# Routed experts with copied weights as the stationary operand and values kept by feature

**Profiler page.** One profiled execution on the slowest core, in us unless ns is written; L12 is line 12 of the kernel. 1 busy time (PEld: TensorE's weight loads), 2 busy tenths in 40 slices (PEclk: granted clock), 3 DMA queues, 4 the chain that ended last, 5 costly groups with the idle time before them and its releaser, 6 DMA issues.

```text
span 716.5 us, 12740 instructions
## 1 busy us (share of the span) xinstructions
PE 658.1 (92%) x4387; PEld 579.1 (81%) x4387; DVE 482.8 (67%) x1243; ACT 253.1 (35%) x727; POOL 217.1 (30%) x272
## 2 busy tenths in 40 slices
PE   7599999879978999999987899999999996999997
PEld 6388988737766777777767899999999995888885
DVE  4867777544521666555558788787877875788885
ACT  1165655437233333333351233323333222233222
POOL 0522121130221312322105444544445445122121
PEclk9589999968589999999996999999999998999999
DMA  8970000021202111111130000000000000000000
GB/s 243 330 196 1 2 2 2 1 80 53 113 27 81 38 30 46 38 30 45 23 118 1 1 2 2 1 1 1 1 2 1 1 1 1 10 21 24 23 22 24
DMA packets 24468, 29.37 MB, mean 41 GB/s; under 512 B 4851, under 2 KB 22293, under 8 KB 23893
## 3 DMA queue, kind: packets, MB, share of 16 engines
q1 hardware_dynamic: 20421, 21.34, 9.7%
q0 software_dynamic: 1872, 5.11, 2.7%
q10 hardware_dynamic: 2112, 2.10, 0.9%
HBM read 24.35 MB, written 4.19 MB: 40 GB/s over the span
## 4 chain that ended last, share of the span: by engine, by line
PE 68%; DVE 5%; issue 4%; ACT 1%; POOL 1%; POOLq 0%; DVEq 0%; ACTq 0%
PE ps L1566 13%; PE ps L1738 11%; PE ps L1664 9%; PE ps L1642 8%; PE ps L1651 4%; PE ps L1559 4%; PE ps L1657 4%; PE ps L1520 3%; PE ps L1632 1%; PE ps L1528 1%; PE ps L1506 1%; PE ps L1449 1%; PE ps L1615 1%; PE ps L1746 1%; PE ps L1458 1%
## 5 line engine op out<-in xcount | busy, mean ns | idle before, releaser
L1566 PE MATMUL ps<-w,work 128*128 x468 | 120.4, 380 | 0.3 <-ACT work L694 0.3
L1033 DVE TENSOR_TENSOR work<-ps,b 128x256 f32<-128x256 f32 x117 | 49.6, 424 | 75.7 <-PE ps L1566 74.6
L1566 PEld LDWEIGHTS ps<-w,work 128*128 128x128 f32 x468 | 79.8, 190 | 6.7 <-issue 0.6
L1664 PE MATMUL ps<-krbd,rot 128*128 128x154 f32 x512 | 79.7, 300 | 0.0
L694 ACT ACTIVATE work<-ps 128x256 f32<-128x256 f32 x117 | 44.9, 384 | 94.2 <-PE ps L1559 94.2
L497 POOL DMA_INDIRECT lg_all<-xn_dram,tok_i x39 | 38.3, 983 | 122.2 <-PE ps L1559 89.9
L1664 PEld LDWEIGHTS ps<-krbd,rot 128*128 128x128 f32 x512 | 72.8, 195 | 0.1
L525 POOL TENSOR_TENSOR pc<-pc,pmax 128x616 f32<-128x616 f32 x32 | 38.9, 1217 | 56.7 <-DVE pmax L1157 56.7
L521 POOL TENSOR_TENSOR pc<-pc,psm 128x616 f32<-128x616 f32 x32 | 39.7, 1241 | 43.4 <-DVE psm L1165 43.4
L1642 PE MATMUL ps<-vw_hi,pcT_hi 128*128 128x256 f32 (+1 forms) x160 | 48.6, 304 | 0.0
L1642 PE MATMUL ps<-vw_lo,pcT_hi 128*128 128x256 f32 (+1 forms) x160 | 45.6, 285 | 0.0
(11 more groups left out here) (255 smaller groups left out, 1541.7 us busy)
## 6 DMA issues: line engine op xcount, KB each, us to landing
w<-in_L_ffn_w SPq DMA_DIRECT2D x6, 1024.0 KB
b<-in_L_ffn_b SPq DMA_DIRECT2D x3, 1024.0 KB, 4.8
x<-in_x ACTq DMA_DIRECT2D x4, 512.0 KB, 10.0
xn_dram<-payload SPq DMA_DIRECT2D x16, 128.0 KB, 1.7
we<-in_L_ffn_We SPq DMA_DIRECT2D x2, 1024.0 KB, 7.4
out<-y SPq DMA_DIRECT2D x16, 128.0 KB, 1.7
trig<-in_c_trig SPq DMA_DIRECT2D x1, 1024.0 KB, 11.3
b<-in_L_xattn_w_out SPq DMA_DIRECT2D x1, 1024.0 KB, 12.1
```

What stands on the lines that cost most here:

```text
L1033: nc.vector.tensor_tensor(h0[:, s], ps[:, s, D:2 * D], b0[:, l, bass.ds(e, 1), :].squeeze(1), ALU.add).then_inc(sB["l_sb"], 1)
L1566: last = nc.tensor.matmul(ps[:, s, D:2 * D], hT[:, s, m, :], w0[:, bass.ds(e, 1), l, m, :].squeeze(1), start=m == 0, stop=m == DK - 1)
L1664: last = nc.tensor.matmul(ps[:, g, 2 * LK * q:2 * LK * (q + 1)], rot[:, g, w, q, :], krbd[:, w, v].rearrange("p a k -> p (a k)"), start=Fa ...
```

**Timings so far.**

- median of 3 runs: 716.9 us
- profiled execution: 718.28 us, span 716.5 us
- mean granted TensorE clock: 0.938
- TensorE busy: 658.1 us (92%)
- VectorE busy: 482.8 us (67%)
- ScalarE busy: 253.1 us (35%)
- GpSimd busy: 217.1 us (30%)

**Reference program.**

```python
vals, idx = jax.lax.top_k(probs, K)                 # K = 2, E = 8
h = relu(einsum('bsd,edo->ebso', x, w1) + b1[:, None, None, :])
h = relu(einsum('ebso,eop->ebsp', h, w2) + b2[:, None, None, :])
y = relu(einsum('ebso,eop->ebsp', h, w3) + b3[:, None, None, :])
onehot = one_hot(idx, E)
w_tok = einsum('bske,bsk->bse', onehot, vals)
ind = onehot.max(axis=2)
v = einsum('ebso,bse->eo', y, w_tok)                # one vector of 256 per expert
out = einsum('bse,eo->bso', ind, v)
```

**Patch.** For each chunk VectorE copies the weights of the first two layers of its expert into a fixed buffer (`stage`) and their biases into a small one (`bst`). The matmuls of those layers take 128x128 blocks of the copy as the stationary operand and the values, by feature, as the moving one, so that their output is by feature too and is the next layer's input after one evacuation. ScalarE does that with bias and ReLU in one activation per half. The last layer is as before. Both biases are loaded as 32 rows of 128 and transposed once (`bT`), in place of two broadcast loads. A chunk's inputs are still transposed, now between last layers of the iteration before. The staged copies lie in the first two thirds of the buffer that held the broadcast biases.

```diff
+        bl = carve(P)[0:HIDDEN * E * DK]
+        stage = room[:, 0:NSTR * HIDDEN * DK * D].rearrange("p (s l k d) -> p s l k d", s=NSTR, l=HIDDEN, k=DK)
...
-        hT = w_(1).rearrange("p s (k q) -> p s k q", k=DK)
-        h0 = w_(2)
+        hx, h1, h2 = (w_(q).rearrange("p s (k q) -> p s k q", k=DK) for q in range(3))
...
# GpSimd, before a gather
-                    pool.wait_ge(sB["tp_ps"], NL * NSTR * (it - 1) + s + 1)
+                    pool.wait_ge(sB["tp_ps"], NSTR * (it - 1) + s + 1)
...
# ScalarE
+            copies(sC["kvc_ps"], 1, bT[:].rearrange("p l e m -> p (l e m)"), ps[:, 6, 0:HIDDEN * E * DK], sC["kvc_sb"])
...
-            def evac(it, k):
-                l, s = k // NSTR, k % NSTR
-                act.wait_ge(sB["tp_ps"], STEPS * it + k + 1)
-                nc.scalar.activation(hT[:, s], ps[:, s, 0:D].rearrange("p (k q) -> p k q", k=DK),
-                                     ACT.Relu if l else ACT.Copy).then_inc(sB["tp_sb"], 1)
+            def gathered_inputs(it, s):
+                act.wait_ge(sB["tp_ps"], NSTR * it + s + 1)
+                nc.scalar.activation(hx[:, s], ps[:, 3 + s, 0:D].rearrange("p (k q) -> p k q", k=DK), ACT.Copy).then_inc(sB["tp_sb"], 1)
+
+            def hidden(it, l, s):
+                act.wait_ge(sB["l_ps"], STEPS * it + NSTR * l + s + 1)
+                for m in range(DK):
+                    last = nc.scalar.activation((h1, h2)[l][:, s, m], ps[:, 3 * l + s, P * m:P * m + P], ACT.Relu, bias=bst[:, s, l, m:m + 1])
+                last.then_inc(sB["h_sb"], 1)
...
# VectorE
-            def add_bias(it, k, e):
-                l, s = k // NSTR, k % NSTR
-                dve.wait_ge(sB["l_ps"], STEPS * it + k + 1)
-                nc.vector.tensor_tensor(h0[:, s], ps[:, s, D:2 * D], b0[:, l, bass.ds(e, 1), :].squeeze(1), ALU.add).then_inc(sB["l_sb"], 1)
+            def stage_weights(it, s, e):
+                wait(dve, sB["h_sb"], HIDDEN * NSTR * (it - 1) + NSTR + s + 1)
+                nc.vector.tensor_copy(bst[:, s], bT[:, :, bass.ds(e, 1), :].squeeze(2))
+                nc.vector.tensor_copy(stage[:, s], w0[:, bass.ds(e, 1), 0:HIDDEN].squeeze(1)).then_inc(sB["staged"], 1)
+
+            def add_bias(it, s, e):
+                dve.wait_ge(sB["l_ps"], STEPS * it + HIDDEN * NSTR + s + 1)
+                wait(dve, sB["v_done"], NSTR * (it - 1) + s + 1)
+                nc.vector.tensor_tensor(y0[:, s], ps[:, s, D:2 * D], b0[:, HIDDEN, bass.ds(e, 1), :].squeeze(1), ALU.add).then_inc(sB["l_sb"], 1)
...
             def chunks(it, e):
+                e_next = []
+                if it < NIT - 1:
+                    e_next = [expert_of(it + 1, s) for s in range(NSTR)]
+                mask_part(it)
+                if it < NIT - 1:
+                    for s in range(NSTR):
+                        stage_weights(it + 1, s, e_next[s])
...
+                for s in range(NSTR):
+                    add_bias(it, s, e[s])
+                    if s:
+                        gather_sum(it, s - 1, e)
+                    weigh(it, s)
                 gather_sum(it, NSTR - 1, e)
                 return e_next
...
# TensorE
-            def transpose_step(it, k):
...
-                src = g0 if k < NSTR else h0
+            def transpose_inputs(it, s):
+                pe.wait_ge(gathered[s], 16 * (it + 1))
+                wait(pe, sB["h_sb"], HIDDEN * NSTR * (it - 1) + NSTR + s + 1)
+                for m in range(DK):
+                    last = nc.tensor.transpose(ps[:, 3 + s, P * m:P * m + P], g0[:, s, P * m:P * m + P], ident[:])
+                last.then_inc(sB["tp_ps"], 1)
+
+            def hidden_layer(it, l, s):
+                if l == 0:
+                    pe.wait_ge(sB["tp_sb"], NSTR * it + s + 1)
+                    pe.wait_ge(sB["staged"], NSTR * it + s + 1)
+                    wait(pe, sB["l_sb"], NSTR * (it - 1) + s + 1)
                 else:
-                    pe.wait_ge(sB["l_sb"], STEPS * it + k - NSTR + 1)
...
+                    pe.wait_ge(sB["h_sb"], HIDDEN * NSTR * it + NSTR * (l - 1) + s + 1)
                 for m in range(DK):
...
+                    for k in range(DK):
+                        last = nc.tensor.matmul(ps[:, 3 * l + s, P * m:P * m + P], stage[:, s, l, k, P * m:P * m + P], (hx, h1)[l][:, s, k, :],
+                                                start=k == 0, stop=k == DK - 1)
+                last.then_inc(sB["l_ps"], 1)
...
+            def last_layer(it, s, e):
+                pe.wait_ge(sB["h_sb"], HIDDEN * NSTR * it + NSTR * (HIDDEN - 1) + s + 1)
                 for m in range(DK):
-                    last = nc.tensor.matmul(ps[:, s, D:2 * D], hT[:, s, m, :], w0[:, bass.ds(e, 1), l, m, :].squeeze(1),
+                    last = nc.tensor.matmul(ps[:, s, D:2 * D], h2[:, s, m, :], w0[:, bass.ds(e, 1), HIDDEN, m, :].squeeze(1),
                                             start=m == 0, stop=m == DK - 1)
                 last.then_inc(sB["l_ps"], 1)
 
             def chunks(it, e):
                 e_next = None
...
+                for l in range(HIDDEN):
+                    for s in range(NSTR):
+                        hidden_layer(it, l, s)
+                    if l == 0 and it < NIT - 1:
                         e_next = experts_of(it + 1)
+                for s in range(NSTR):
+                    last_layer(it, s, e[s])
+                    if it < NIT - 1:
+                        transpose_inputs(it + 1, s)
                 return e_next
```

More of the change, by code:

```diff
@@ L31 @@
 STEPS = NL * NSTR
+HIDDEN = NL - 1
 RING = 4
@@ L36 @@
 NP2 = H // 2
-CW = 17
+CW = 19
 SCALE = float(np.float32(1.0) / np.float32(np.sqrt(np.float32(2 * RD))))
@@ L107, in build @@
         ctxT = sb("ctxT", [P, DK, B, LK])
+        bT = sb("bT", [P, HIDDEN, E, DK])
+        bst = sb("bst", [P, NSTR, HIDDEN, DK])
         early = ExitStack()
@@ L294, in build @@
         w0_in = sem("w0_in")
-        b0_in = [sem(f"b0_in{l}") for l in range(NL)]
+        b0_in = sem("b0_in")
         const_set = sem("const_set")
@@ L303, in build @@
             "const rstd xn_ready xT_ps xT_sb lg_ps lg_sb chain gexp pT_ps ind_ps ind_sb rank_ps payload rowhot rowhot_used "
-            "tok_ready route_ready tp_ps tp_sb l_ps l_sb y_ready v_ps v_sb v_done vsum_zero o_ps x2_ready stats aggr").split()}
+            "tok_ready route_ready tp_ps tp_sb l_ps h_sb staged l_sb y_ready v_ps v_sb v_done vsum_zero o_ps x2_ready stats aggr").split()}
         stored = [sem(f"b_stored{r}") for r in range(RING)]
@@ L379, in _ @@
                 sp.dma_start(dst, io[n]).then_inc(c_w, 16)
+            for l, n in enumerate(("L0_ffn_b1", "L0_ffn_b2")):
+                sp.dma_start(bl[E * DK * l:E * DK * (l + 1)], io[n].rearrange("e (m p) -> (e m) p", p=P)).then_inc(c_w, 16)
             sp.dma_start(wout, io["L1_xattn_w_out"].rearrange("(q p) n -> p q n", p=P)).then_inc(c_w, 16)
@@ L397, in _ @@
                 sp.dma_start(io["xn_dram"][P * (TPB * b + j):P * (TPB * b + j + 1), :], xng[:, n % RING, :]).then_inc(stored[n % RING], 16)
[L399 to L409, removed]
+            sp.wait_ge(sC["vw_ps"], 2 * NJ)
+            sp.dma_start(b0[:, HIDDEN], io["L0_ffn_b3"].partition_broadcast(P)).then_inc(b0_in, 16)
+            sp.wait_ge(sB["l_ps"], NL * NCH)
             for k in range(DK):
@@ L688, in _ @@
             evac_values(1)
-            def evac(it, k):
-                l, s = k // NSTR, k % NSTR
-                act.wait_ge(sB["tp_ps"], STEPS * it + k + 1)
-                nc.scalar.activation(hT[:, s], ps[:, s, 0:D].rearrange("p (k q) -> p k q", k=DK),
-                                     ACT.Relu if l else ACT.Copy).then_inc(sB["tp_sb"], 1)
-            def chunks(it):
-                for k in range(STEPS):
-                    evac(it, k)
-            for it in range(NIT):
-                chunks(it)
+            def gathered_inputs(it, s):
[7 more added lines that the diff above has]
+            for s in range(NSTR):
+                gathered_inputs(0, s)
+            for it in range(NIT):
+                for l in range(HIDDEN):
+                    for s in range(NSTR):
+                        hidden(it, l, s)
+                if it < NIT - 1:
+                    for s in range(NSTR):
+                        gathered_inputs(it + 1, s)
             act.wait_ge(sB["ind_ps"], 1)
@@ L708, in _ @@
             nc.scalar.activation(v0_hi[:], ps[0:E, 5, 0:D], ACT.Copy).then_inc(sB["v_sb"], 1)
-            act.wait_ge(sB["l_sb"], NL * NCH)
+            act.wait_ge(sB["l_ps"], NL * NCH)
             act.wait_ge(c_w, CW * 16)
@@ L1028, in expert_of @@
                 return nc.vector.value_load(ce_i[0:1, bass.ds(NSTR * it + s, 1)], min_val=0, max_val=E - 1)
-            def add_bias(it, k, e):
-                l, s = k // NSTR, k % NSTR
-                dve.wait_ge(sB["l_ps"], STEPS * it + k + 1)
-                nc.vector.tensor_tensor(h0[:, s], ps[:, s, D:2 * D], b0[:, l, bass.ds(e, 1), :].squeeze(1), ALU.add).then_inc(sB["l_sb"], 1)
+            def stage_weights(it, s, e):
```

(46 more changed lines are left out.)

**After the run.** New time over old: 0.9646, so faster.

The changed kernel takes 692.0 us (median of 4 runs, 689.7 to 693.5) against 717.2 us for the kernel before in the same comparison: a ratio of 0.9646, with a 95% interval of 0.9611 to 0.968. The forecast was 699.5 us with a range from 692 to 708; the direction was right, the gain was 25 us instead of 17. Applied to the 716.9 us that the forecast started from, the ratio gives 691.5 us, just under the range.

The account below looks back on a forecast made before the run. The prediction took TensorE to bound the expert stage. From 716.9 us it took off 19 us for shorter iterations and added 2 us once, for about 699.5 us, 8 times in 10 between 692 and 708.

Parts of the forecast that it names:

- the stall it carried over: Expert stage: TensorE stands some 0.6 us an iteration at reading the next experts and waiting for VectorE, kept unchanged.
- a hidden layer of eight records: First two layers on TensorE: eight matmul records of 128 columns should stay at about 0.87 us a layer.
- The step that failed: Expert stage: an iteration is 9 x 0.87 + 3 x 0.22 + 0.6 = 9.1 us, 13 of them 118 us instead of 137.
- The first parts: TensorE's work in an iteration: nine layers of 0.87 us and three transpose pairs of 0.22 us.
- The one-off cost: Start of the expert stage: first staging, one more transpose and an earlier evacuation cost perhaps 2 us once.
- TensorE bounds the stage: Expert stage, 226.4 to 363.4 us: TensorE sets its 137 us, 10.5 us for each of 13 iterations.
- the price of the transposes: TensorE in the expert stage: dropping six of nine transpose pairs saves 6 x 0.217 = 1.3 us per iteration.
- Staging on VectorE: VectorE, per chunk: copying 1,024 elements takes 0.65 us, with the biases 0.8 us; VectorE just keeps up.
- the two activations that evacuate a hidden layer: ScalarE, after each hidden layer: some 0.7 us as an estimate, hidden behind two other chunks.
- The feared way to slower: VectorE: copies of 1.22 us delay the biases that free PSUM banks; iteration 10.9 us, kernel 720 us; slower 0.05.

**Why the prediction was wrong: the stall it carried over was no longer there.**

**Main cause of the 25 us.** Two things make up nearly all of it, both in the expert stage, which shrank from 137.0 to 111.7 us: TensorE has fewer transposes to do, and it no longer stands still. The transposes between the layers are gone: 156 transposes put back into the changed kernel, waiting for nothing, lengthened its stage by 16.5 us. TensorE's read of the next experts no longer stops the array: with that read left out of the kernel before, its stage fell by 7.3 us. The remaining waits for VectorE, through which the first two layers no longer pass, are gone too: with one sum moved behind the next bias in the kernel before, its stage fell by another 1.5 us (by single traces; the times of these two runs overlap). On the other side a hidden layer of eight records takes about 0.895 us, as its evacuations start at 297.06, 297.96 and 298.85 us, where the old one took 0.868 us: 78 layers x 0.027 = 2.1 us lost. Together that is 23.2 of the 25.3 us. Of the other 2.1 us some 1.6 us are, as an estimate, three waits for VectorE that were still left with the sum moved (0.77 to 0.78 us of the weight loads each; one matmul starts 0.75 us after the one before it there, instead of 0.22) and that the changed kernel's trace does not have; no run took them out by themselves. The last half microsecond is open.

**The step that failed.** The prediction counted an iteration as nine layers, three pairs of transposes and 0.6 us of standing at the read and waiting for VectorE, 9.1 us in all. The first parts were nearly right (8.6 us instead of 8.5). The 0.6 us, carried over unchanged, did not remain: three iterations in a row took 8.62 us each, and TensorE was busy for all 112.8 us of the stage. Over 13 iterations the term is 7.8 us, about the whole distance between the forecast gain of 17.4 us and the measured 25.2 us. In the kernel before, the read alone accounts for 7.3 us of the stage.

**Why the stall was there, and why it went.** The read is as long as before, about 1.7 us on TensorE's instruction queue (1.6 to 1.8 us over the iterations of either kernel). In the traces the array works on during the read with the matmuls that were queued ahead of it, and no later one starts until the read has ended. In the kernel before, each layer's matmuls had to wait for the evacuation of their own transposes, so the queue was held close to the array. In one iteration that evacuation ended at 303.96 us, the read began at 304.2 us, the array had work until about 305.3 us, and the read ended at 305.9 us. In the changed kernel the three chunks of the first layer need inputs that were transposed between the last layers of the iteration before (the last was evacuated at 296.56 us) and the PSUM bank that VectorE's last bias frees:

```profile
296.28 0.41 DVE L1046 TENSOR_TENSOR work<-ps,b 128x256 f32<-128x256 f32 x1
```

That bias ended at 296.69 us and was the last to be waited for. The read began at 296.9 us, about 0.9 us after the first of the three chunks, with work queued until about 298.65 us (three chunks of 0.895 us from 295.97 us); it ended at about 298.5 us. The other iterations of the two traces agree: when the read began, the array had 1.0 to 1.1 us of queued work in all 12 iterations before and 1.65 to 1.9 us in all 12 after. With the read done twice in the changed kernel, 12 waits of 19.8 us in all appeared and the span grew by 20.4 us, so the margin is as thin as these times say. So the new order of dependencies hides what the prediction took for a fixed price. No run moved the read alone in the kernel before, so that the order by itself is enough is read from the traces. The changed kernel also computes fewer addresses on TensorE's queue (78 operations of about 50 ns instead of 234); their share was not tried, but only two of 46 ns lay between the evacuation and the read.

The Trainium skill, in "TensorE: Matmul & The Clock Gate", section "Architectural detail: the array is 16× 32×32, not 1× 128×128", gives TensorE a queue of 64 entries; no run here shows that number, only that in the changed kernel the array worked on through a read of about 1.7 us.

**The one-off cost.** The prediction added 2 us for the first staging and the earlier bias transpose. The first expert matmul began at 226.59 us instead of 226.36 us. It began between 223.7 and 226.4 us in the three profiled runs of the old order and between 225.0 and 226.6 us in the three of the new one, so no such cost can be seen. The first three stagings lay at 210 to 212.4 us, under the matmuls and gathers that come before the stage. That this term was up to 2 us too large nearly offset, by luck, the 2.1 us by which the layers were too small. The prediction's own terms also add up to 699.9 us, not 699.5.

**What held.** That TensorE bounds the stage held, and so did the price of the transposes (16.9 us forecast, 16.5 us measured). Staging on VectorE was forecast at 0.65 us and 0.17 us a chunk and took 0.69 us and 0.17 us, and the two activations that evacuate a hidden layer took 0.63 us for an estimated 0.7. The feared way to slower, copies of 1.22 us that hold back the biases, did not come: VectorE was busy 5.4 to 5.7 of 8.62 us.

The Trainium skill, in "VectorE: DVE Perf Modes", section "What auto-detection actually checks", says that a one-source operation with source and destination in SBUF can run at two elements a cycle in float32 (if their outermost dimensions are even or equal) and a tensor-tensor operation cannot. The trace agrees: 0.69 us for the copy of 1,024 elements against 1.22 us for a tensor-tensor operation of 1,024.

**What to carry to other kernels.**

An "issue" gap is not a fixed price of the instruction that stands there: compare the length of that instruction with the work queued on the engine when it starts, and ask how far the change lets the queue run ahead. When a change removes a dependency just before such an instruction, forecast the iteration both with and without the stall and give both in the range. In the changed kernel the read just fitted under the queued work, and a second one showed in full: 20 us over 12 iterations.

**What was not expected of the hardware.**

The trace gave wrong or incomplete names to waits on TensorE: of 12 gaps that vanished or shrank when the read was left out of the kernel before, six were put down to VectorE (at three of them VectorE was late as well), and with the read done twice 12 waits went to ScalarE, whose evacuation had ended 2.6 us earlier in the one shown. And a float32 record of 128 columns with its own weight load came every 112 ns (0.895 us for eight), while transposes of the same width came every 108 ns (0.217 us for two); why was not tried.
